# Four float products of 256 columns per graph, each as three products of halves

## The edit

Each of the four float products (adjacency by gated features, the two hops, adjacency by masked h3) is replaced by three fp32r products. The transposed adjacency is split once per graph into `adj_hi` and `adj_lo` and kept in six slots for layers 0 and 3; the node mask moves from the adjacency onto h3. ScalarE makes the high parts and takes over the scaling of the transition; VectorE makes the low parts of gb, g2s, the transition and q1, GpSimd those of the adjacency and of the masked h3. The two score columns go to a tile of their own, `s_ij`. The steps of all engines are in another order, with other numbers, and the pipeline is up to three steps longer. The diff, cut to its core:

```diff
 SLOTS = 4
+HOLD = 6
 EPS = 1e-5
-DEPTH = 8
+DEPTH = 11
 
 
...
         h0 = sb("h0", [P, 2, F])
...
         ones_zeros = sb("ones_zeros", [P, 2])
-        gb = sb("gb", [P, F])
+        gb_hi = sb("gb_hi", [P, F], F32R)
+        gb_lo = sb("gb_lo", [P, F], F32R)
+        adj_hi = sb("adj_hi", [P, HOLD, N], F32R)
+        adj_lo = sb("adj_lo", [P, HOLD, N], F32R)
...
             def load(g):
                 wait(sp, x1_done, g.n - SLOTS + 1)
                 sp.dma_start(x_in[:, g.s, :], x[g.n]).then_inc(x_loaded[g.s], 16)
-                wait(sp, adjm_done, g.n - SLOTS + 1)
+                wait(sp, adj_split, g.n - SLOTS + 1)
                 wait(sp, blo_done, g.n - SLOTS + 1)
-                sp.dma_start(adj_t[:, g.s, 0:N], adj_tr[g.n]).then_inc(adj_t_loaded[g.s], 16)
+                sp.dma_start(adj_t[:, g.s, 0:N], adj_tr[g.n]).then_inc(adj_loaded[g.s], 16)
                 wait(sp, deg_done, g.n - SLOTS + 1)
                 wait(sp, alpha_done, g.n - SLOTS + 1)
                 sp.dma_start(adj_in[:, g.s, :], adj[g.n]).then_inc(adj_loaded[g.s], 16)
...
 
-                for piece, back in ((load_gates, 0), (load_scores, 0), (load_w2, 0), (load_w1, 0),
-                    (load_mask, 0), (load_hops, 0), (load_qk, 0), (load_v, 0), (load_rows, 5),
-                    (load_bias, 4), (load, 0), (store, 8)):
+                for piece, back in ((load_rows, 0), (load_scores, 0), (load_gates, 0), (load_w2, 0),
+                    (load_v, 0), (load_mask, 0), (load_hops, 0), (load_w1, 0), (load_bias, 0),
+                    (load_qk, 0), (store, 11), (load, 0)):
                     if (g := in_flight(t, k, back, G)):
...
+            def adj_lo_part(g):
+                pool.wait_ge(adj_hi_done, g.n + 1)
+                pool.tensor_tensor(adj_lo[:, g.n % HOLD, :], adj_t[:, g.s, 0:N], adj_hi[:, g.n % HOLD, :].bitcast(F32), ALU.subtract)\
+                    .then_inc(adj_split, 1)
...
+            def h3m_lo_part(g):
+                pool.wait_ge(h3m_hi_done, g.n + 1)
+                pool.tensor_tensor(h3m_lo[:], h3m[:], h3m_hi[:].bitcast(F32), ALU.subtract).then_inc(h3m_split, 1)
...
             def base_beta(g):
                 first_use(pool, g, w2_scaled, 1)
                 pool.wait_ge(d_done, g.n + 1)
+                wait(pool, base_done, g.n - 1)
                 pool.tensor_scalar(base_r[:, g.s2, :], beta_w2[:], rho[:, g.s:g.s + 1], 1.0, ALU.mult, ALU.mult)\
                     .then_inc(base_r_done, 1)
...
             def step(t, k):
-                for piece, back in ((rstd1, 3), (shift1, 3), (base_sum, 6), (x2_sum, 4), (degree_scale, 1),
-                    (shift0, 1), (rstd2, 4), (shift2, 4), (base_beta, 4), (base_x, 4), (rstd3, 6),
-                    (edge_lo_part, 1), (shift3, 6), (x1_sum, 2), (rstd4, 5), (hidden_scale, 5), (rstd0, 0),
-                    (base_h2, 4), (x1_bias, 3)):
+                for piece, back in ((degree_scale, 1), (adj_lo_part, 2), (base_h2, 5), (shift3, 7),
+                    (hidden_scale, 6), (base_x, 4), (base_beta, 5), (shift0, 1), (base_sum, 5),
+                    (x1_sum, 2), (rstd2, 4), (shift2, 4), (edge_lo_part, 1), (x1_bias, 3), (rstd1, 2),
+                    (h3m_lo_part, 7), (shift1, 2), (rstd4, 5), (x2_sum, 3), (rstd0, 0), (rstd3, 6)):
...
-            def adjm(g):
-
-                first_use(act, g, mask_in, 16)
-                loaded(act, adj_t_loaded, g)
-                wait(act, agg3_done, g.n - SLOTS + 1)
-                act.activation(adjm_t[:, g.s, :], adj_t[:, g.s, 0:N], ACT.Copy,
-                               scale=mask_sb[:, g.n:g.n + 1]).then_inc(adjm_done, 1)
...
+            def adj_hi_copy(g):
+                loaded(act, adj_loaded, g)
+                wait(act, agg3_done, g.n - HOLD + 1)
+                act.activation(adj_hi[:, g.n % HOLD, :], adj_t[:, g.s, 0:N], ACT.Copy).then_inc(adj_hi_done, 1)
+
             def gb_copy(g):
                 act.wait_ge(gates_done, g.n + 1)
                 act.wait_ge(deg_ready, g.n + 1)
-                act.activation(gb[:], B0[:, 0:F], ACT.Copy, scale=deg_inv[:, g.s:g.s + 1]).then_inc(gb_copied, 1)
+                act.activation(gb_hi[:], B0[:, 0:F], ACT.Copy, scale=deg_inv[:, g.s:g.s + 1]).then_inc(gb_copied, 1)
...
             def g2s_copy(g):
                 act.wait_ge(g2s_done, g.n + 1)
-                act.activation(g2s[:], B1[:, 0:F + 2], ACT.Copy).then_inc(g2s_copied, 1)
+                act.activation(s_ij[:], B1[:, F:F + 2], ACT.Copy).then_inc(s_ij_copied, 1)
+                act.activation(g2s_hi[:], B1[:, 0:F], ACT.Copy).then_inc(g2s_copied, 1)
...
+            def transition(g):
+                act.wait_ge(row_inv_done, g.n + 1)
+                act.activation(trans[:], B1[:, N:2 * N], ACT.Copy, scale=row_inv[:]).then_inc(trans_done, 1)
+
             def trans_copy(g):
                 act.wait_ge(trans_transposed, g.n + 1)
-                act.activation(trans_t[:], B1[:, 0:N], ACT.Copy).then_inc(trans_copied, 1)
+                act.activation(trans_t_hi[:], B1[:, 0:N], ACT.Copy).then_inc(trans_copied, 1)
 
             def q1_copy(g):
                 act.wait_ge(hop1_done, g.n + 1)
-                act.activation(q1[:], A1[:, 0:F], ACT.Copy).then_inc(q1_done, 1)
+                act.activation(q1_hi[:], A1[:, 0:F], ACT.Copy).then_inc(q1_done, 1)
...
+            def h3_mask(g):
+                first_use(act, g, mask_in, 16)
+                act.wait_ge(h3_done, g.n + 1)
+                act.activation(h3m[:], h3[:, g.s2, :], ACT.Copy, scale=mask_sb[:, g.n:g.n + 1]).then_inc(h3m_done, 1)
+                act.wait_ge(h3m_done, g.n + 1)
+                wait(act, agg3_done, g.n)
+                act.activation(h3m_hi[:], h3m[:], ACT.Copy).then_inc(h3m_hi_done, 1)
...
             def step(t, k):
-                for piece, back in ((hi_gates, 0), (hi_k2u, 0), (edge_columns, 0), (hi_w2, 0), (hi_w1, 0),
-                    (hi_k10, 0), (hi_mv, 0), (norm1, 2), (hidden_relu, 4), (h1_hi, 2), (gb_copy, 1),
-                    (t_copy, 6), (norm0, 0), (s_hi_copy, 1), (norm2, 3), (g2s_copy, 2), (agg_scale, 1),
-                    (sh_hi_copy, 3), (scores, 2), (adjm, 2), (softmax, 6), (norm3, 5), (h3_hi, 5),
-                    (trans_copy, 2), (l0_copies, 0), (edge_scale, 0), (q1_copy, 2), (sz_hi_copy, 4)):
+                for piece, back in ((hi_w1, 0), (hi_gates, 0), (hi_k2u, 0), (hi_w2, 0), (hi_k10, 0),
+                    (edge_columns, 0), (transition, 2), (norm0, 0), (trans_copy, 2), (h3_hi, 6),
+                    (hidden_relu, 4), (h3_mask, 6), (q1_copy, 2), (norm2, 3), (l0_copies, 0), (norm1, 1),
+                    (t_copy, 6), (h1_hi, 1), (sh_hi_copy, 3), (edge_scale, 0), (adj_hi_copy, 0),
+                    (gb_copy, 0), (g2s_copy, 1), (norm3, 5), (hi_mv, 0), (softmax, 6), (scores, 1),
+                    (sz_hi_copy, 4), (agg_scale, 0), (s_hi_copy, 0)):
...
+                wait(dve, aggr_done[0], g.n)
...
 
+            def gb_lo_part(g):
+                dve.wait_ge(gb_copied, g.n + 1)
+                dve.scalar_tensor_tensor(gb_lo[:], B0[:, 0:F], deg_inv[:, g.s:g.s + 1], gb_hi[:].bitcast(F32),
+                                         ALU.mult, ALU.subtract).then_inc(gb_split, 1)
...
                 first_use(dve, g, k2u_filled, 1)
+                dve.wait_ge(s_ij_copied, g.n + 1)
+                dve.tensor_scalar(si[:], s_ij[:, 1:2], score_bias[:], None, ALU.add).then_inc(si_done, 1)
+
+            def g2s_lo_part(g):
                 dve.wait_ge(g2s_copied, g.n + 1)
-                dve.tensor_scalar(si[:], g2s[:, F + 1:F + 2], score_bias[:], None, ALU.add).then_inc(si_done, 1)
+                dve.tensor_tensor(g2s_lo[:], B1[:, 0:F], g2s_hi[:].bitcast(F32), ALU.subtract)\
+                    .then_inc(g2s_split, 1)
+
+            def trans_lo_part(g):
+                dve.wait_ge(trans_copied, g.n + 1)
+                dve.tensor_tensor(trans_t_lo[:], B1[:, 0:N], trans_t_hi[:].bitcast(F32), ALU.subtract)\
+                    .then_inc(trans_split, 1)
+
+            def q1_lo_part(g):
+                dve.wait_ge(q1_done, g.n + 1)
+                dve.tensor_tensor(q1_lo[:], A1[:, 0:F], q1_hi[:].bitcast(F32), ALU.subtract)\
+                    .then_inc(q1_split, 1)
 
             def attention(g):
...
-
-            def transition(g):
-                dve.wait_ge(row_inv_done, g.n + 1)
...
@@ -883,16 +930,17 @@
                                          ALU.mult, ALU.add).then_inc(y_done, 1)
 
             def step(t, k):
-                for piece, back in ((fill_scores, 0), (scale_mask, 0), (lo_k2u, 0), (scale_w2, 0),
-                    (lo_gates, 0), (degree_clamp, 1), (x2_relu, 5), (node_rho, 5), (sz_lo_part, 7),
-                    (lo_w1, 4), (stats2, 5), (edge_clamp, 2), (mean2, 5), (h1_lo, 4), (stats4, 6),
-                    (gate, 8), (lo_k10, 3), (edge_inv, 2), (gate_scale, 8), (lo_mv, 4), (x3_sum, 7),
-                    (degree_inv, 2), (mean4, 6), (stats3, 7), (stats0, 1), (edge_hi_part, 2), (si_add, 4),
```

(91 more changed lines are left out.)

## What the kernel has to compute

```python
h = relu(layernorm(x)); x = x + relu(cat([h, (adj @ h) / max(deg, 1e-6)]) @ W0.T)      # layer 0
h = relu(layernorm(x))                                                              # layer 1
e = leaky_relu(sj[None, :] + si[:, None] + ab, 0.2)   # sj, si from (h @ Wv + bv) @ aw
T = adj * exp(e);  T = T / (T.sum(-1) + 1e-12)
x = x + relu(h @ Wk[0] + (T @ h) @ Wk[1] + (T @ T @ h) @ Wk[2] + bk.sum(0))
h = relu(layernorm(x))                                                              # layer 2
x = x + hconv(layer_norm(relu(hconv(h, adj, W1, b1)), gamma, beta), adj, W2, b2) + h
h = relu(layernorm(x))                                                              # layer 3
q, k = split(h @ Wqk);  agg = adj @ (k * mask)
w = mask * sum(q * agg, -1) / sqrt(256)
x = x + softmax(w)[:, None] * (h @ Wv)
# hconv(h) = D * (H @ (B * (H.T @ (h @ W)))) + b, H = (adj != 0), D and B from its sums
```

## Baseline

| | before |
|---|---|
| median of 3 runs | 1581.03 us (1579.88 to 1581.62) |
| the profiled execution's own time | 1580.92 us |
| span of the profile | 1579.1 us |
| TensorE (PE) busy | 1544.9 us, 98% |
| VectorE (DVE) busy | 1291.2 us, 82% |
| ScalarE (ACT) busy | 1107.9 us, 70% |
| GpSimd (POOL) busy | 1168.1 us, 74% |
| the chain that ended last | 97% PE, 1% DVE |
| memory traffic | 35 GB/s over the span |

### Profiler output for the unedited kernel

How to read it: one execution, slowest core, us unless ns; L and a number is a source line. 1 busy time by engine, 2 the same in 40 slices (tenths; PEclk the granted TensorE clock), 3 DMA queues, 4 the chain that set the end, 5 groups by cost and what they waited for, 6 DMA issues and landing times.

```text
span 1579.1 us, 34478 instructions
## 1 busy us (share of the span) xinstructions
PE 1544.9 (98%) x9256; PEld 1354.5 (86%) x9256; DVE 1291.2 (82%) x5651; ACT 1107.9 (70%) x3211; POOL 1168.1 (74%) x2451
## 2 busy tenths in 40 slices
PE   5999999999999999999999999999999999999996
PEld 4788888888888888888888888888888888888885
DVE  4788888888888888888888888888888888888875
ACT  3677777777777777777777777777777777777763
POOL 2777777777777777777777777777777777777773
PEclk7999999999999999999999999999999999999998
DMA  4111111111111111111111111111111111111100
GB/s 128 38 32 41 31 31 42 31 31 42 31 31 41 31 31 41 31 32 39 33 31 38 35 31 38 34 31 37 36 31 35 38 31 35 38 31 35 34 12 17
DMA packets 78735, 56.83 MB, mean 36 GB/s; under 512 B 9168, under 2 KB 78160, under 8 KB 78544
## 3 DMA queue, kind: packets, MB, share of 16 engines
q1 hardware_dynamic: 78544, 54.63, 11.5%
HBM read 37.82 MB, written 16.78 MB: 35 GB/s over the span
## 4 chain that ended last, share of the span: by engine, by line
PE 97%; DVE 1%; ACT 0%; issue 0%; POOL 0%; DMA 0%; SPq 0%; POOLq 0%; DVEq 0%; ACTq 0%
PE bank L907 89%; PE bank L1044 2%; PE bank L980 2%; PE bank L955 2%; PE bank L1060 1%; PE bank L995 1%; PE bank L1000 1%; DVE stats L695 0%; DMA ab_sb<-ab 0%; SPq L264 0%; POOL rstd L357 0%; POOL x L404 0%; DVE w L669 0%; DVE h1t_lo L791 0%; DVE mean_var L700 0%
## 5 line engine op out<-in xcount | busy, mean ns | idle before, releaser
L357 POOL TENSOR_TENSOR rstd<-mean_var,minus_half 128x1 f32<-128x1 f32 x640 | 351.2, 549 | 196.9 <-DVE mean_var L700 196.9
L492 ACT ACTIVATE h<-x,shift,rstd 128x256 f32<-128x256 f32 x384 | 231.3, 602 | 6.5 <-POOL shift L371 6.4
L404 POOL TENSOR_TENSOR x<-hop_max,x1b 128x256 f32<-128x256 f32 x128 | 94.9, 741 | 140.7 <-DVE hop_max L820 140.7
L907 PE MATMUL bank<-w_hi,h1t_hi 128*128 128x258 f32 (+1 forms) x512 | 185.2, 362 | 2.4 <-DVE h1t_lo L791 2.4
L542 ACT ACTIVATE h1t_hi<-bank 128x256 fp32r<-128x256 f32 x128 | 49.1, 384 | 197.3 <-PE bank L980 197.3
L695 DVE BATCH_NORM_STATS2 stats<-x 128x6 f32<-128x256 f32 x384 | 157.7, 411 | 20.2 <-POOL x L404 1.5
L907 PE MATMUL bank<-w_lo,h1t_hi 128*128 128x258 f32 (+1 forms) x512 | 174.0, 340 | 0.0
L907 PE MATMUL bank<-w_hi,h1t_lo 128*128 128x258 f32 (+1 forms) x512 | 172.6, 337 | 0.0
L907 PE MATMUL bank<-w_hi,sz_hi 128*128 128x256 f32 x512 | 166.8, 326 | 0.9 <-DVE sz_lo L836 0.9
L820 DVE TENSOR_TENSOR hop_max<-bank,bk_neg 128x256 f32<-128x256 f32 x128 | 54.4, 425 | 120.7 <-PE bank L907 120.7
L907 PE MATMUL bank<-w_hi,sz_lo 128*128 128x256 f32 x512 | 144.2, 282 | 0.0
(11 more groups left out here) (144 smaller groups left out, 5559.3 us busy)
## 6 DMA issues: line engine op xcount, KB each, us to landing
x_in<-x SPq DMA_DIRECT2D x128, 128.0 KB, 2.2
out<-y SPq DMA_DIRECT2D x128, 128.0 KB, 1.7
adj_t<-adj_tr SPq DMA_DIRECT2D x128, 64.0 KB, 1.8
adj_in<-adj SPq DMA_DIRECT2D x128, 64.0 KB, 1.8
w<-wk SPq DMA_DIRECT2D x3, 256.0 KB, 5.3
w<-w0t SPq DMA_DIRECT2D x2, 256.0 KB, 2.8
w_raw<-w2t SPq DMA_DIRECT2D x1, 512.0 KB, 4.1
w<-w1t SPq DMA_DIRECT2D x1, 512.0 KB, 5.0
```

What stands on the lines that cost most here:

```text
L357: pool.tensor_tensor(r, mean_var[n][:, g.s, 1:2], minus_half[:], ALU.pow)\
L404: pool.tensor_tensor(x2[:, g.s, :], hop_max[:, g.s2, :], x1b[:, g.s2, :], ALU.add)\
L492: act.activation(dst, src, ACT.Relu, bias=shift[n][:, g.s:g.s + 1], scale=rstd[n][:, g.s:g.s + 1]).then_inc(done, 1)
L907: mm = pe.matmul(dst, a, b, start=start and i == 0, stop=stop and i == len(pairs) - 1, skip_group_check=not (start and stop))
```

## Forecast, written ahead of the run

The prediction took TensorE to bound the kernel wherever the change acts: 1581 us, less 41 for the products, plus 8 of new waiting and 3 for the start and deeper pipeline, gives 1551 us, range 1538 to 1574 us.

## On the chip

Change in run time: -1.4%.

| | before | after |
|---|---|---|
| median, 4 runs each | 1581.3 us | 1558.99 us (1557.76 to 1559.76) |
| ratio to before, with its 95% interval | | 0.986 (0.9843 to 0.9877) |
| span of the profile | 1579.1 us | 1556.9 us |
| period of one graph in steady state | 11.87 us | 11.60 us |
| span less 127 periods: start, filling, draining | 72.0 us | 84.1 us |

What follows compares the result with a forecast made beforehand.

Steps and rivals of the forecast that it cites:

- TensorE bounds the kernel in steady state: Whole pipeline between 60 and 1540 us: TensorE busy 1478.92 of 1480 us, one graph following the next at 11.86 us.
- 0.08 us per product, 0.32 us per graph, 41 us: Four products per graph on TensorE: float 0.43 us each, three halves 0.35 us; 41 us saved over 128 graphs.
- 8 us of new waiting on TensorE: Splits put a ScalarE copy and VectorE subtraction between TensorE's products: 0.06 us of waiting per graph, 8 us in all.
- the 11.0 us that were forecast: VectorE's busy time per period: 9.93 us before, about 1.05 us more from new subtractions, in a period of 11.54 us.
- 3 us for the start and the deeper pipeline: Outside steady state: pipeline two stages deeper on TensorE, more weights split ahead of the first graph; 3 us more.
- The way to the slower side: VectorE's fixed order makes TensorE wait in every graph: TensorE waits for halves 0.40 us a graph, 51 us, giving 1594 us; slower by over 0.2% had chance 0.09.
- the places named: Where TensorE would wait above all: for the halves of q1 and of the transition between the hops.

## Looking back

### Why the prediction was right on the time, and which of its terms were not

The main cause of the 22 us is that TensorE, which is busy without a gap in steady state, needs 0.27 us less for each graph: three fp32r products of 256 columns take 0.36 us (0.12 us each) where one float product takes 0.43 us. Turning all four back into float products, with every split and the new order kept, made the kernel 36.7 us slower (1559.0 to 1595.7 us) and the period 0.296 us longer. The time was forecast as 1551 us with a range of 1538 to 1574 us, and came out at 1559.0. In steady state the forecast won 33 us net, 41 less 8, and the kernel 34.3. That these are so near is in part luck: the gain was put 3 us too high and what the new order and its waiting take from it 5 us too high, and the two errors cancel. The miss of 8 us is the start and the ends.

- **TensorE bounds the kernel in steady state.** Right, before and after: it is busy 1400.00 of 1400 us between 100 and 1500 us in both.
- **0.08 us per product, 0.32 us per graph, 41 us.** Right in kind, too large in size. The halves were counted at 0.35 us a group and measured 0.36, so a product is worth 0.072 to 0.074 us, 0.296 us per graph. The period fell by 0.270 us, as the new order with float products is 0.026 us longer than the kernel before. That is 34.3 us over 127 graphs; the forecast let all 128 have the gain. With the two hops alone turned back into float products the period rose by 0.144 us, half of 0.296.
- **8 us of new waiting on TensorE.** Too large: in steady state it is about 2.5 us, most of it in one graph of eight and not for one of the new halves, but for the subtraction of sz, which was there before; the rest is inside hop 2. The new order and this waiting together take 3.3 us, the 37.6 us of the four products (127 x 0.296) less the 34.3 us won. VectorE did fill up, from 9.97 to 10.73 us per period, close to the 11.0 us that were forecast, but the new lists leave each new subtraction time enough: the low part of g2s follows its copy at once, with six products beside it.
- **3 us for the start and the deeper pipeline.** This is the step that failed: it is 12.1 us (span less 127 periods, 72.0 us before and 84.1 us after). In the old order, with all splits, it is 75.3 us; in the new order with the old start, 81.1 us; with the new start too, 84.1 us. Read as steps, that is 3 us for the splits, 6 us for the new order with its two more steps on TensorE, and 3 us for the start. Only the last has runs and traces of its own: with the old start the first transposes of layer 0 come 4.5 us earlier, the span is 2.9 us shorter, and the kernel took 1555.5 us. The other two rest on the span and period of one profile each, one of them a kernel that waits in every graph, and a shallower pipeline in the new order wasn't tried; so how the 9 us divide isn't shown. The clock has a part in it that the forecast didn't count: the granted clock was 0.83 in the first 60 us before and 0.77 after, 0.78 and 0.76 in the last 20 us. By these four numbers (0.06 of 60 us and 0.02 of 20 us) up to 4 of the 12 us, an estimate, are the clock.
- **The way to the slower side: VectorE's fixed order makes TensorE wait in every graph.** It did not happen in this kernel, but it is what the change does without the new order. With the halves in the old steps the kernel took 1693.5 us, 7.1% more than before, and TensorE waited 101 us for one subtraction, the low part of g2s. Of the places named, the halves of q1 and of the transition, one was right: the transition's low part, with 1.1 us of other products beside it in the old steps, held up the first hop by about 0.25 us in every graph, and q1, with 1.4 us beside it, held up nothing once the loads stood ahead of the store. The larger wait, 0.89 us per graph, was in neither place: g2s had 1.0 us, and its low part has to be read before its bank is used again.

So the new order has no gain of its own in this kernel (with it and float products 1595.7 us, 1% slower than before), and yet the products had none in the old steps as they were tried: the new order goes with the 12 us outside the steady state and keeps over a microsecond of waiting per graph away. Whether the old steps with the subtraction of g2s put first in VectorE's list would do as well wasn't tried.

The Trainium skill ("FP8 and Floating Point Precision", TensorE Precision Notes) says that a true float product is four passes, high by high, high by low, low by high and low by low. The trace comes near it: 0.43 us for 256 columns is 3.6 times the 0.12 us of one fp32r product. By that page the change leaves out the fourth pass; an estimate of a quarter of 0.43 us, 0.11 us per product, is more than the 0.07 us measured.

### What to carry to other kernels

Where TensorE is the limit all the time, three fp32r products of 256 columns are worth 0.07 us less than one float product, and the rest of the question is who makes the halves. Count the distance on TensorE between the product that fills a bank and the next use of that bank, and put at least the copy, the subtraction and their queueing in products of other stages there; one such place that is short cost 0.9 us per graph here, and a second 0.25 us, which no wait list showed and which only the same 0.055 us between the subtraction's end and the product's start, graph after graph, gave away. And count the ends apart from the steady state: what a deeper pipeline and more splits cost there is paid once, 9 us here with what the clock takes, which is a quarter of what 128 graphs brought. The granted clock at the ends differs between kernels and between runs of one kernel: look at it before a difference of a few microseconds is put down to an edit.

### What the runs showed of the hardware that was not expected

- A float product shares its cost with an fp32r product that comes next: by the starts it seems to take 0.25 us, and the product behind it 0.42 us where it takes 0.23 us alone (706.98, 707.23 and 707.65 us in the kernel with float products). With a float transpose behind it, it has the whole 0.43 us itself (710.34 to 710.77 us). In the first case only the sum over both can be used.
- fp32r products of 256 columns start 0.117 to 0.120 us apart, and 128x512 ones 0.23 us; the recorded duration of the former is 0.28 us. The Trainium skill ("TensorE: Matmul & The Clock Gate", Back-to-back issue gap) gives 262 cycles of the 2.4 GHz clock as the isolated gap of one matmul of 256 columns, 0.109 us. At a granted clock of 1.00 the trace has 0.117 to 0.120 us.
- The order of a step's store and its loads in the one queue is worth about 178 us in the old order of steps: 1870.5 to 1872.8 us with the store ahead of the loads, and 1693.5 us with the loads first.
- A mean clock of 0.994 or 0.991 in runs of one kernel, the one whose two hops are float products, goes with 1571.4 to 1571.9 us or 1576.7 us. In steady state the granted clock is 1.00 in its profile; it is lower in the first 60 us and the last 20 us.
